# Moving the second batch's routing one chunk later in a two-layer attention and mixture-of-experts kernel

**Trace summary.** The page is one execution under the profiler, slowest core; times in us unless marked ns, Lnnn a source line. Parts: engine busy times, 40 slices in busy tenths (PEclk is TensorE's granted clock), DMA queues, the critical chain, the costliest instruction groups (busy, mean ns, idle before and its releaser), DMA issues.

```text
span 514.4 us, 8762 instructions
## 1 busy us (share of the span) xinstructions
PE 487.6 (95%) x3259; PEld 363.8 (71%) x3261; DVE 258.9 (50%) x776; ACT 201.4 (39%) x416; POOL 85.3 (17%) x124
## 2 busy tenths in 40 slices
PE   1999999999999999999999999999999999999994
PEld 0556445647899978655565356656999999999993
DVE  4557898675557355796668652522322222222220
ACT  2637655472437534455646641301222222222221
POOL 2234400004020300200000000370021121121122
PEclk9989999999999999999999999999999999999999
DMA  8721007997122310182000030196886676676612
GB/s 293 221 48 41 2 1 240 367 373 244 59 77 88 101 45 21 52 293 75 2 1 2 1 122 0 49 320 204 290 260 191 217 258 190 218 260 191 218 21 28
DMA packets 43383, 73.13 MB, mean 142 GB/s; under 512 B 3553, under 2 KB 33729, under 8 KB 43332
## 3 DMA queue, kind: packets, MB, share of 16 engines
q1 hardware_dynamic: 34580, 60.47, 35.4%
q0 software_dynamic: 4336, 6.75, 6.0%
q10 hardware_dynamic: 4416, 5.26, 3.2%
HBM read 56.35 MB, written 14.51 MB: 138 GB/s over the span
## 4 chain that ended last, share of the span: by engine, by line
PE 80%; DVE 10%; DMA 5%; issue 2%; ACT 2%; POOL 1%; ACTq 0%; DVEq 0%; POOLq 0%
PE PS L1986 17%; PE PS L2001 9%; PE PS L877 9%; PE PS L1895 7%; PE PS L887 6%; PE PS L1768 5%; PE PS L1781 5%; PE PS L908 3%; PE PS L1906 3%; DVE W L1080 3%; PE PS L401 3%; PE PS L380 2%; PE PS L375 2%; DMA CT<-in_ctxT 2%; PE PS L896 2%
## 5 line engine op out<-in xcount | busy, mean ns | idle before, releaser
L1080 DVE TENSOR_REDUCE W<-PS 128x2 f32<-128x512 f32 x128 | 83.7, 686 | 36.5 <-PE PS L877 35.7
L1986 PE MATMUL PS<-PR,W 128*128 128x128 f32 x836 | 96.5, 275 | 0.0
L1986 PEld LDWEIGHTS PS<-PR,W 128*128 128x128 f32 x836 | 94.9, 192 | 0.1
L877 PE MATMUL PS<-W 32*128 32x256 f32 x512 | 83.1, 399 | 2.2 <-DVE W L1080 1.8
L887 PE MATMUL PS<-W 32*128 32x512 f32 x256 | 78.7, 638 | 0.2
L877 PEld LDWEIGHTS PS<-W 32*128 32x128 f32 x512 | 55.1, 184 | 25.4 <-issue 11.9
L2001 PE MATMUL PS<-W,PR 128*128 x228 | 52.5, 380 | 0.8 <-ACT PR L2720 0.8
L2771 POOL DMA_INDIRECT out<-PR,slots x19 | 29.7, 1563 | 134.5 <-ACT PR L2720 131.3
L1239 ACT ACTIVATE PR<-PS 128x512 f32<-128x512 f32 x64 | 35.2, 596 | 32.4 <-PE PS L887 32.3
L2001 PEld LDWEIGHTS PS<-W,PR 128*128 128x128 f32 x228 | 41.9, 190 | 6.1 <-issue 1.2
L1239 ACT ACTIVATE W<-PS 128x512 f32<-128x512 f32 x64 | 34.5, 597 | 22.0 <-PE PS L887 21.8
(11 more groups left out here) (271 smaller groups left out, 609.4 us busy)
## 6 DMA issues: line engine op xcount, KB each, us to landing
W<-in_rguT SPq DMA_DIRECT2D x19, 1408.0 KB, 6.1
W<-in_L_ffn_W SPq DMA_DIRECT2D x16, 512.0 KB, 9.8
W<-in_rdT SPq DMA_DIRECT2D x5, 768.0 KB, 9.5
scratch_rows<-W SPq DMA_DIRECT2D x1, 2860.0 KB
VR<-scratch_rows SPq DMA_DIRECT2D x19, 130.0 KB, 5.4
W<-in_mask SPq DMA_DIRECT2D x2, 1024.0 KB, 13.1
scratch_x<-W SPq DMA_DIRECT2D x1, 2048.0 KB, 15.2
PR<-scratch_x SPq DMA_DIRECT2D x16, 128.0 KB, 2.2
```

Of the source, the lines that this page charges most:

```text
L877: m = pe.matmul(PS[:, bank, q * FK:(q + 1) * FK], QT[r:r + 32, g, c:c + 128], KT[r:r + 32, g, b * FK:(b + 1) * FK], start=True, stop=True)
L1080: dve.tensor_reduce(NM[:, s % 2, q:q + 2, c], PS[:, m_bank(use), :].rearrange("p (q n) -> p q n", q=2), AX, ALU.max).then_inc(sem("m_free" ...
L1986: m = pe.matmul(PS[:, bank, j * 128:(j + 1) * 128], W[:, o:o + 128], XS[:, r % 2, k, :], start=(k == 0), stop=(k == 1))
```

**Timings so far.**

| | us |
|---|---|
| median of three runs | 517.52 |
| profiled execution, its own time | 515.76 |
| its span | 514.4 |
| TensorE busy in the span | 487.6 |
| stretch 295.50 to 354.40 (shared expert): TensorE busy | 58.90 |
| stretch 354.40 to 366.50 (into the routed tiles): TensorE busy | 11.26 |
| stretch 366.50 to 480.00 (routed tiles): TensorE busy | 113.50 |
| one whole chunk in the chain: up, down | 3.44, 1.73 |
| half-wide sixth block in the chain: up | 1.82 |
| batch 1 logits on TensorE: end in the chain | 319.47 |
| one tile of up weights, issue to landing (median) | 6.0 |
| one tile of rows, issue to landing (median) | 5.3 |

**Reference program.**

```python
def _L1_ffn_ref(x, sg, su, sd, rg, ru, rd, wr, rb):
    H, I, E_ROUTED, TOP_K = (256, 704, 7, 2)
    def _expert(h, g, u, d):
        return jnp.einsum('...i,hi->...h', jax.nn.silu(h @ g.T) * (h @ u.T), d)
    shared_out = _expert(x, sg, su, sd)
    logits = x @ wr.T + rb
    probs = jax.nn.softmax(logits, axis=-1)
    scores, idx = jax.lax.top_k(probs, TOP_K)
    scores = scores / scores.sum(axis=-1, keepdims=True)
    w = jnp.sum(scores[..., None] * jax.nn.one_hot(idx, E_ROUTED, dtype=x.dtype), axis=-2)
    out = shared_out
    for e in range(E_ROUTED):
        out = out + w[..., e:e + 1] * _expert(x, rg[e], ru[e], rd[e])
    return out
x = x + _L0_xattn_ref(_layernorm(x), ctx, ctx, mask0, ...)   # then the layer 0 experts
x = x + _L1_xattn_ref(_layernorm(x), ctx, ctx, mask1, ...)
x = x + _L1_ffn_ref(_layernorm(x), ...)
```

**Modification.** The turn, the logits and the ranks of the second batch each move to the next chunk. The division of step 6 moves behind VectorE's first chunk product. The expert table is made in the same chunk as the places. SyncE issues the first three loads of up weights together, ahead of its wait for the scatters.

```diff
@@ second_pe, beside1
-            elif n == 2:
+            elif n == 3:
                 pe.wait_ge(*at(1, "rows", 8))
                 turn_batch("rows1_1", rows_for(1, 1))
-            elif n == 3:
+            elif n == 4:
                 taken(6, "rows1_1")
                 claim(7, "logits1_1")
                 filled(7, logits_pe(1, 4, 4, 7))
-            elif n == 4:
+            elif n == 5:
                 claim(7, "ranks1")
                 filled(7, ranks_pe(2))
@@ second_dve, beside1
             if n == 0:
+                dve_divide(1, 6, v)
                 dve_divide(1, 7, v)
...
-            elif n == 2:
+            elif n == 3:
                 dve_xt("rows1_1", 1)
-            elif n == 3:
+            elif n == 4:
                 dve.wait_ge(*full(7, "logits1_1"))
                 freed(7, logits_dve(1, 4, 4, 7))
                 dve.wait_ge(*full_free(7, "logits1_1"))
                 whole(choose_experts(v, 2))
-            elif n == 4:
+            elif n == 5:
                 gates1(v)
                 dve.wait_ge(*full(7, "ranks1"))
                 whole(places1(v, full_free(7, "ranks1")))
-            elif n == 5:
                 whole(tables1(v))
 
-        dve_divide(1, 6, v)
         shared_dve(beside1)
@@ tiles1, sp_way
-            load_up(0)
-            sp.wait_ge(sem("mul"), CHUNKS - 4)
-            load_up(1)
+            for r in range(UPS):
+                load_up(r)
             sp.wait_ge(sem("scattered"), SCATTERED[2])
             load_x(0)
             load_x(1)
-            load_up(2)
```

**Outcome.** The edit cost 0.85% of the run time.

The changed kernel takes 521.22 us (median of 6 runs, 520.15 to 527.88) where the kernel before takes 516.43 (6 runs, 515.12 to 518.65). The ratio is 1.0085, with a 95% interval of 1.0057 to 1.0113: slower by 0.9%. One of the six executions, that of 527.88 us, was in a slower state with a lower granted clock, and the ratio leaves it out.

The account below looks back on a forecast made before the run. The prediction took TensorE to bound the kernel where the change acts. Reaching tile 0 later (+4.6 us) less the tile 2 wait (-0.8) gave +3.8 us, that is 521.3 us, with a range of 518.3 to 524.3.

Parts of the forecast that it names:

- TensorE bounds the stretch and every new stall counts: Shared expert and routed stretch after it: TensorE busy all 58.90 and 113.50 us, so any stall in its order adds time.
- The division, put behind VectorE's first chunk product, costs about 1.5 us: Start of the shared expert: the division of step 6 ends after the turn needs its bank, stalling TensorE about 1.5 us.
- The places come 9.4 us later: Second batch's routing: places ready near 336.5 instead of 327.2, scatters starting near 337.4 instead of 328.0, a 9.4 us shift.
- VectorE's crowded chunk costs about 0.6 us: Chunk 5 of the shared expert, crowded on VectorE: it makes TensorE about 0.6 us late.
- TensorE waits some 2.3 us for the rows of tile 0: First routed tile: rows requested near 358.9, flying 3 to 4 us, land near 362.3; TensorE wants them at about 360.0.
- The wait for the rows of tile 2 goes: Routed tile 2: the three weight loads are over when its rows fly, so the 0.76 us wait should go.

**Why the time came out as predicted, and which step was wrong.**

The time was forecast at 521.3 us and measured at 521.22. So close a hit is luck, in two ways. The forecast added 3.8 us to 517.52, the median of three executions of the kernel before; with three more that median is 516.43, and the change cost 4.8 us. And one of the steps behind the 3.8 us failed, and another cause of nearly the same size stood in its place.

**The main cause.** The second batch's routing runs one chunk later, so GpSimd's 16 scatters of routed rows run 9 us later against the shared chunks. From some 11 to 15 us after the first of them, semaphore signals of TensorE to ScalarE and VectorE are held: they are counted microseconds after their matmul's end, several at once, and silu's comes 2.8 us after the last scatter's instruction ends. With the change, that falls on chunk 10: its gate product ends at 356.27 us, silu starts at 361.98, and TensorE's down product waits 1.93 us, the largest of the three new waits (the others are 1.6 us for the division and 1.0 where VectorE has the gates, the places and the expert table to make ahead of its next product). Without the 16 scatters, and all else of the change kept, that silu is on time, the wait is gone, and the kernel takes 517.74 us where the whole change, measured with it, takes 520.05. The routing moved alone gives 1.0056 of the kernel before, the division alone 1.0018, the early weight loads alone 1.0002, the whole change 1.0085 and, measured again, 1.0111.

**TensorE bounds the stretch and every new stall counts: right.** In a profile of the changed kernel the new waits of TensorE are 2.0, 1.6 and 1.0 us, less 0.4 us of waits for rows that went, 4.2 in all. The stretch from the first shared matmul to the first up product of tile 2 is 4.6 us longer, and the median 4.8 (521.22 - 516.43), or 5.7 where it was measured again (520.05 - 514.38).

**The division, put behind VectorE's first chunk product, costs about 1.5 us: right as a stall.** The turn waits 1.57 us (the times given for it, 300.00 + 0.7 - 299.04, make 1.66 rather than 1.5). With the division moved alone the kernel took 515.47 us against 514.69, a ratio whose interval (0.9997 to 1.0039) doesn't exclude zero.

**The places come 9.4 us later: right.** They came 9.0 us later against the first shared matmul (40.5 us after it, before 31.5). The reason given holds: ScalarE's gate stands between the logits and silu of the half-wide chunk, and the places wait behind that chunk's product.

**VectorE's crowded chunk costs about 0.6 us: right in kind, 1.0 us in size.** The down product of chunk 6 waits 1.0 us: gates, places and the expert table now stand ahead of VectorE's next product and the residual sums around it, and the wait ends with the second of these sums.

**TensorE waits some 2.3 us for the rows of tile 0, which the late scatters delay: wrong.** This was the failed step. The forecast had the rows requested 9.4 us later, in flight for 3 to 4 us, and wanted by TensorE about 2.3 us before they land. The request was right, 9.1 us later against the first shared matmul. The flight had no row behind it: the median over the kernel before was 5.3 us, the two loads of 130 KB requested here from 360.78 us on took a median of 2.2. The Trainium skill's page "DMA: Bandwidth & Descriptors", section "Anatomy of one DMA — SWDGE (gpsimd) path", fits a fixed 2.0 us plus the bytes over 436 GB/s; an estimate by it is 2.3 us for 130 KB, and the trace agrees, though these loads are SyncE's. The rows of tile 0 landed at 362.96, 65.3 us after the first shared matmul. Without the scatters' hold TensorE came to tile 0 65.3 us after that matmul too, in the kernel without the 16 scatters. So they were just in time, with no margin; in the second trace of the changed kernel they were 0.4 us early. When tiles 0 and 1 read padding rows that lay ready, the down product of chunk 10 still waited 1.88 us and the kernel took 522.66 us, no less than the 520.05 of the whole change. The held signals made a wait of 1.93 us where 2.3 us for rows had been put, which is why the sum came near. The hold could have been read from the profile before: there, silu of chunk 9 started 5.0 us after its gate product, with a releaser shown only as remote, and it cost nothing because VectorE's product ended 0.4 us ahead of TensorE's need. With the change the end of the hold moved by 9.0 us with the scatters, TensorE's need for the product behind it by 6.7 us (one whole chunk of 5.2 plus stalls), and 0.4 us of slack became a wait of 1.9.

**The wait for the rows of tile 2 goes: only partly.** It was 0.76 us before. With the whole change it was gone in one profile, where the lower clock had kept TensorE back, and 0.44 us in another, with the early loads alone 0.63, and with the whole change but no scatters 0.91. So the early weight loads don't remove it by themselves: these rows are asked for when tile 0's have been taken, and the 0.5 MB store and the two weight loads of 768 KB that ScalarE issues are in flight then too. How much each of them adds wasn't tried.

**The clock.** In the first profile of the changed kernel the granted clock fell to its lower level for 3.4 us from about 364.6, when TensorE had been at work again for 1.3 us behind its 1.93 us of idling. The windows view shows it at 0.69 on average here (first line), and at 1.00 in the second profile (second line), where TensorE resumed at 359.99 behind 1.95 us of idling (the clock is the third figure from the end):

```profile
365.00:370.00 5.00, 5.00 (x24) 4.21 (x23) 2.08 (x7) 0.00 (x0) 0.00 (x0) 0.69 1.03 317
```

```profile
360.00:365.00 5.00, 5.00 (x30) 4.49 (x31) 2.82 (x8) 0.30 (x1) 0.00 (x0) 1.00 0.91 273
```

From the down product that had waited to tile 0's first up product the first takes 5.68 us and the second 3.99, so the fall costs about 1.7 us when it happens. To tile 2 the difference is 1.3 us (84.53 against 83.21), as the first then didn't wait for the rows of tile 2. It was not in the forecast, and isn't needed for the median. By the Trainium skill, "TensorE: Matmul & The Clock Gate", Part 1, the lower clock is the default state and activity releases it; the fall behind an idle stretch agrees with that, while the second profile shows that a stall of this length need not bring it.

**What to carry to other kernels.**

When a block of routing or scatter work is moved, look for what the other engines did during it before: a silu or product that starts microseconds after its input was ready, with "remote", "issue" or an unknown queue as its releaser, may be a delay that travels with the scatters, as it did here, and its cost depends on the slack it meets. Ask for each step put behind an engine's product whether it fitted into a wait ahead of that product; the division did, before it was moved, for free. A total that comes out right doesn't show that its terms are, so check the largest term by the wait it should leave in the trace.

**What the runs showed of the hardware.**

Semaphore signals of TensorE, VectorE and ScalarE can be held for several microseconds around runs of GpSimd's indirect DMAs, here four or sixteen one behind the other. In the trace of the kernel before, 44 or 45 of some 1,730 recorded signals are counted over 0.5 us after their instruction's end; all of them lie between the start of one of GpSimd's five such runs and 6 us after its last. In the changed kernel it is 42 to 48 by the way of matching signals to instructions, again all there. With the 16 scatters left out it is 31 to 34, all in the four runs that remain. The single indirect DMAs of the routed tiles, about 8 us apart, show none. A signal whose own record is missing is matched to the next one, so some of the counts may be too high; the late starts of ScalarE and VectorE don't depend on that. In the 16 scatters the long hold begins only some 11 to 15 us after the first one. Whether GpSimd's issue of the descriptors or the transfers themselves hold the signals, and by what path, stays open: no run separated them. The three early weight loads alone don't do it.
